# Splitting softmax maxima on VectorE ahead of a 16-bit turn, with two neighbouring changes at the stage seams

### What is the reference?

```python
x = x + L0_xattn(_layernorm(x), ctx)   # layer norms of q and ctx, softmax attention, sigmoid gate, output norm
x = x + L0_ffn(_layernorm(x))          # silu(x W1) * (x W2), gelu(. H1), gelu(. H2), W3
x = x + L1_xattn(_layernorm(x), ctx)   # plain softmax attention
x = x + L1_ffn(_layernorm(x))          # relu(x W1 + b1) W2 + b2
# in both attentions
scores = einsum('bhqd,bhkd->bhqk', q, k) * 8 ** -0.5
attn = softmax(scores, axis=-1)        # takes the maximum of each row off before the exponential
out = einsum('bhqk,bhkd->bqhd', attn, v)
```

### Which lines change?

VectorE now cuts the maxima before they are turned. Four small operations write them as three 16-bit pieces and a copy of one (`top_high`, `top_rest`, `top_middle`, `top_low`), interleaved with the layer norms' statistics; each waits for the one before it. TensorE turns the 16-bit pieces by a product with a 16-bit identity matrix, and ScalarE copies the result once into `pieces`, from which it is sent. ScalarE's spreading and rounding copies, its copy of the turned maxima and two VectorE operations go. In the second attention VectorE also closes the heads ahead of the residual sum.

With it come two other changes. At the seam into the second attention, the projections, the first unit's scores and maxima, and the norms of the first units are made inside the last chunk of the first feed-forward; the second attention's fill is shorter by two steps of products of zeros and by its first projections. At the seam out of it, the first two chunks of the last feed-forward are normalised early, the second in a bank of its own; its first chunk's second product starts by quarters, and its last chunk is turned, added and stored in two halves. The diff, cut to its core:

```diff
-        {(-2, 0): 2, (-1, 0): 2, (-1, 1): 8, (0, 0): 2, (1, 0): 2, (1, 1): 6})
+        {(0, 0): 2, (1, 0): 2, (1, 1): 6})
...
+    MEASURED = 0 if gated else 5
+    NORMALISED = 0 if gated else 3
+    SCORED = 0 if gated else 1
...
-        rounded = sb("rounded", [P, 2, P], BF16)
-        rest = sb("rest", [P, P])
-        top_t = sb("top_t", [P, P])
+        rest = sb("rest", [P, GROUPS, 2 * SETS])
...
+                if on(j + 2) and j + 2 >= READY:
+                    project(j + 2)
 
                 if j < 0:
                     turn_in(j + 3, j)
                 lead(j, 1)
-                half_step(j - 2, 1, j + 1, 0)
+                if j + 1 >= SCORED:
+                    half_step(j - 2, 1, j + 1, 0)
...
-                    pe.wait_ge(top_split, 6 * i + 1)
+                    pe.wait_ge(top_split, 4 * i + 4)
                     wait(pe, turned_taken, upto(j + 3))
                     wait(pe, out_t_ready, j - 3)
-                    nc.tensor.transpose(ps_turn[:, 0:P], top_parts[:, i % 2, :, :, :].rearrange("p g c m -> p (g c m)"),
-                                        t.ident[:, :]).then_inc(top_turned, 1)
+                    nc.tensor.matmul(ps_turn[:, 0:P], top_parts[:, i % 2, :, :, :].rearrange("p g c m -> p (g c m)"),
+                                     t.ident_16[:, :], start=True, stop=True).then_inc(top_turned, 1)
...
+            def first_scores(half):
+                half_step(-3 + half, 1 - half, 0, half)
...
-                if on(j):
-                    wait(act, top_ready, 2 * (j + 1))
-                    wait(act, top_turned, j - 1)
-                    each_part = top[:, j % 2, :, :].rearrange("p h (c m) -> p (h c) m", c=2).unsqueeze(2).to_broadcast([P, GROUPS, 4, 2 * SETS])
-                    nc.scalar.activation(top_parts[:, j % 2, :, :, :], each_part, ACT.Copy).then_inc(top_split, 1)
                 split_weights_hi(nc, t, t.opening, act, layer, j)
                 if on(j):
                     act.wait_ge(top_turned, j + 1)
-                    nc.scalar.activation(top_t[:, :], ps_turn[:, 0:P], ACT.Copy).then_inc(top_split, 1)
+                    wait(act, shift_landed[j % 2], landed(j - 2, 2, PER_TILE))
+                    nc.scalar.activation(pieces[:, j % 2, :], ps_turn[:, 0:P], ACT.Copy).then_inc(pieces_taken, 1)
...
-                if on(i):
-                    act.wait_ge(top_split, 6 * i + 2)
-                    nc.scalar.activation(rounded[:, 0, :], top_t[:, :], ACT.Copy, scale=-1.0).then_inc(top_split, 1)
-                if on(j):
-                    wait(act, top_split, 6 * j + 4)
-                    nc.scalar.activation(rounded[:, 1, :], rest[:, :], ACT.Copy, scale=-1.0).then_inc(top_split, 1)
...
+            def top_rows(i):
+                return top[:, i % 2, :, :].rearrange("p h (c m) -> p (h c) m", c=2)
+
+            def top_high(i):
+                nc.vector.tensor_copy(top_parts[:, i % 2, :, 0, :], top_rows(i)).then_inc(top_split, 1)
+
+            def top_rest(i):
+                dve.wait_ge(top_split, 4 * i + 1)
+                nc.vector.scalar_tensor_tensor(out=rest[:, :, :], in0=top_parts[:, i % 2, :, 0, :], scalar=-1.0,
+                                               in1=top_rows(i), op0=ALU.mult, op1=ALU.add).then_inc(top_split, 1)
+
+            def top_middle(i):
+                dve.wait_ge(top_split, 4 * i + 2)
+                nc.vector.tensor_copy(top_parts[:, i % 2, :, 1::2, :],
+                                      rest[:, :, :].unsqueeze(2).to_broadcast([P, GROUPS, 2, 2 * SETS])).then_inc(top_split, 1)
+
+            def top_low(i):
+                dve.wait_ge(top_split, 4 * i + 3)
+                nc.vector.scalar_tensor_tensor(out=top_parts[:, i % 2, :, 2, :], in0=top_parts[:, i % 2, :, 1, :], scalar=-1.0,
+                                               in1=rest[:, :, :], op0=ALU.mult, op1=ALU.add).then_inc(top_split, 1)
...
+                if on(j) and j >= SCORED:
+                    highest(j, 1)
                 if on(j):
-                    highest(j, 1)
+                    dve.wait_ge(top_ready, 2 * j + 2)
+                    top_high(j)
...
+                    top_rest(j)
...
+                    take_stats(i)
+                if on(j):
+                    top_middle(j)
...
+                    take_moments(i)
+                if on(j):
+                    top_low(j)
+                if on(j + 1) and j + 1 >= SCORED:
                     highest(j + 1, 0)
-                i = j
-                if on(i):
-                    dve.wait_ge(top_split, 6 * i + 3)
-                    nc.vector.scalar_tensor_tensor(out=rest[:, :], in0=rounded[:, 0, :], scalar=t.later[:, 0:1],
-                                                   in1=top_t[:, :], op0=ALU.mult, op1=ALU.add).then_inc(top_split, 1)
-                i = j - 3
...
-                    dve.wait_ge(top_split, 6 * i + 5)
-                    wait(dve, shift_landed[i % 2], landed(i - 2, 2, PER_TILE))
-                    nc.vector.scalar_tensor_tensor(out=pieces[:, i % 2, :], in0=rounded[:, 1, :], scalar=t.later[:, 1:2],
-                                                   in1=rest[:, :], op0=ALU.mult, op1=ALU.add).then_inc(top_split, 1)
...
+                    if level == 2 and last_chunk(i) and o < 2:
+                        project(o)
...
+                    if final and c == 3:
+                        pe.wait_ge(act_ready[LEVELS - 1], 4 * i + 2)
+                        first_scores(0)
...
+                if final:
+                    pe.wait_ge(act_ready[LEVELS - 1], 4 * i + 4)
+                    first_scores(1)
...
+                    if level == 2 and last_chunk(i) and o < 2:
+                        take_qk(o)
...
+                if last_chunk(j):
+                    act.wait_ge(front.in_t_done, N + 1)
+                    take_turned(0)
+                    take_turned(1)
...
+                if last_chunk(j - 1):
+                    highest(0, 0)
+                    highest(0, 1)
...
+                        if last_chunk(j) and o < 3:
+                            measure(2 + o)
+                if last_chunk(j):
+                    normalise(2)
...
+                for n in range(2):
+                    pe.wait_ge(out_taken, i + 1 + n)
+                    if n == 0:
+                        pe.wait_ge(x_done, i)
+                    for k in (2 * n, 2 * n + 1):
+                        last = nc.tensor.transpose(last_half(n)[:, k % 2 * P:(k % 2 + 1) * P], out_t[:, s, k * P:(k + 1) * P], t.ident[:, :])
+                    last.then_inc(back_done, 1)
...
+                    for part in (slice(0, UNIT), slice(UNIT, CHUNK)) if final(i) else (slice(0, CHUNK),):
+                        nc.scalar.activation(out_t[:, s, part], bank(ps_out, s)[:, part], ACT.Identity, bias=t.b2[:, 0:1]).then_inc(out_taken, 1)
...
+                if final(i):
+                    for n in range(2):
+                        rows = t.x[:, i * CHUNK + n * UNIT:i * CHUNK + (n + 1) * UNIT]
+                        dve.wait_ge(back_done, i + 1 + n)
+                        nc.vector.tensor_tensor(rows, last_half(n)[:, 0:UNIT], rows, ALU.add).then_inc(x_done, 1)
```

More of the change, by code:

```diff
@@ L334, in open_counts @@
         nc.vector.tensor_reduce(out=op.piece_row[:, b:b + 1], in_=row_of[:, :, 0:PARTS, b], op=ALU.add, axis=AX.XY)
-    for n in range(2):
-        last = nc.vector.tensor_reduce(out=t.later[:, n:n + 1], in_=row_of[:, :, n + 1:, :], op=ALU.add, axis=AX.XYZ)
-    last.then_inc(op.chain, 1)
+    nc.vector.tensor_copy(t.ident_16[:, :], t.ident[:, :]).then_inc(op.chain, 1)
 def open_values(nc, t, op, dve):
@@ L514, in bank_pair, with tensor_parts, project @@
             return ps_w[:, half * 1024:(half + 1) * 1024]
-        def tensor_program(pe):
+        def tensor_parts(pe):
+            def project(i):
+                if not gated:
+                    wait(pe, ctx_landed[i % CTX], landed(i, CTX, 1))
+                from_ctx = turned[:, i % TURNED, 1, :] if gated else ctx_in[:, i % CTX, :, :].rearrange("p k d -> p (k d)")
+                pe.wait_ge(turned_taken, i + 1)
+                wait(pe, qk_taken, i)
+                wait(pe, v_taken, upto(i - 1))
+                if gated:
+                    wait(pe, gate_exp_ready, upto(i - 1))
+                nc.tensor.matmul(ps_mid[:, 0:UNIT], wq, turned[:, i % TURNED, 0, :], start=True, stop=True)
+                nc.tensor.matmul(ps_mid[:, UNIT:2 * UNIT], wk, from_ctx, start=True, stop=True).then_inc(qk_done, 1)
             def half_step(turned_unit, turned_half, unit, half):
@@ L665, in step, with run, tensor_program @@
                     front_turn_in(nc, t, front, pe, 0, 0, ps_w[:, 0:CHUNK])
[L667 to L680, removed]
+                if not gated and j == N + 2:
+                    front_turn_in(nc, t, front, pe, 1, 1, ps_w[:, 3 * CHUNK:4 * CHUNK], own_bank=True)
+            def run():
+                if gated:
+                    open_tensor(nc, t, op, pe)
+                for j in range(-5, N + 5):
```

(114 more changed lines are left out.)

171 lines of the change are left out of this document (90 added, 81 removed).

### What did one profiled run look like?

One profiled execution on the slowest core, in us unless ns is written; L12 is line 12 of the kernel. 1 busy time (PEld: TensorE's weight loads), 2 busy tenths in 40 slices (PEclk: granted clock), 3 DMA queues, 4 the chain that ended last, 5 costly groups with the idle time before them and its releaser, 6 DMA issues.

```text
span 973.7 us, 33065 instructions
## 1 busy us (share of the span) xinstructions
PE 932.2 (96%) x12363; PEld 721.5 (74%) x12363; DVE 701.6 (72%) x1918; ACT 785.3 (81%) x1541; POOL 356.1 (37%) x543
## 2 busy tenths in 40 slices
PE   6999999999989999999999999899999999989997
PEld 3678778777668888878888887557777777658886
DVE  7789998887776766667667665366676765479985
ACT  7688888888778888888888887478888887758985
POOL 5889999997420000000000000254444442011110
PEclk9999999999999999999999999899999999999999
DMA  6333322211000000000000000022222221000111
GB/s 211 92 96 107 97 82 77 72 39 40 6 0 1 1 0 0 0 0 0 0 0 0 0 0 23 33 77 80 65 69 66 65 70 49 18 1 33 43 44 55
DMA packets 46548, 41.72 MB, mean 43 GB/s; under 512 B 24400, under 2 KB 32592, under 8 KB 46416
## 3 DMA queue, kind: packets, MB, share of 16 engines
q1 hardware_dynamic: 45216, 36.99, 12.4%
q10 hardware_dynamic: 1200, 2.90, 0.8%
HBM read 16.79 MB, written 4.19 MB: 22 GB/s over the span
## 4 chain that ended last, share of the span: by engine, by line
PE 79%; ACT 9%; issue 5%; DVE 4%; DMA 1%; ACTq 0%; SPq 0%; POOL 0%; DVEq 0%; POOLq 0%
PE ps_w L1070 15%; PE ps_w L1069 15%; PE ps_av L594 6%; PE ps_w L544 5%; ACT prob_t L692 4%; PE ps_w L541 3%; PE ps_mid L616 3%; PE ps_w L527 3%; PE ps_mid L617 3%; PE ps_turn L604 2%; ACT v_by_head L769 2%; PE ps_turn L631 2%; PE ps_mid L659 2%; PE p_ps_out L1068 2%; PE p_ps_out L1070 2%
## 5 line engine op out<-in xcount | busy, mean ns | idle before, releaser
L872 DVE TENSOR_REDUCE top<-ps_w 128x16 f32<-128x1024 f32 x128 | 155.9, 1218 | 78.9 <-PE ps_w L541 77.8
L1069 PE MATMUL ps_w<-g_h_lo,w_hi 128*128 128x512 f32 x512 | 206.2, 403 | 1.7 <-DVE g_h_lo L1304 1.7
L1070 PE MATMUL ps_w<-g_h_hi,w_hi 128*128 128x512 f32 x512 | 202.9, 396 | 0.0
L1304 DVE TENSOR_TENSOR g_h_lo<-g_h,g_h_hi 128x512 fp32r<-128x512 f32 x192 | 132.5, 690 | 87.3 <-ACT g_h_hi L1247 83.4
L133 POOL TENSOR_TENSOR front_rstd<-front_spread,minus_half 128x4 f32<-128x4 f32 x33 | 34.9, 1057 | 395.3 <-DVE front_spread L126 395.3
L541 PE MATMUL ps_w<-qk_sets,qk_t 32*64 32x256 f32 x2048 | 141.6, 387 | 0.1
L1247 ACT ACTIVATE g_h_hi<-g_h 128x512 fp32r<-128x512 f32 x192 | 121.3, 632 | 18.6 <-DVE g_h L1314 14.4
L692 ACT ACTIVATE prob_t<-ps_w 128x1024 f32<-128x1024 f32 x128 | 130.6, 1020 | 4.1 <-PE ps_w L544 4.0
L544 PE MATMUL ps_w<-qk_sets,qk_t 32*64 32x256 f32 x2048 | 132.6, 374 | 0.0
L1069 PEld LDWEIGHTS ps_w<-g_h_lo,w_hi 128*128 128x128 f32 x512 | 96.5, 189 | 25.2 <-DVE g_h_lo L1304 3.5
L1070 PEld LDWEIGHTS ps_w<-g_h_hi,w_hi 128*128 128x128 f32 x512 | 96.8, 189 | 21.4
(11 more groups left out here) (159 smaller groups left out, 2100.1 us busy)
## 6 DMA issues: line engine op xcount, KB each, us to landing
qk_sets<-qk_t SPq DMA_DIRECT2D x252, 64.0 KB, 1.9
ctx_in<-in_ctx SPq DMA_DIRECT2D x32, 128.0 KB, 2.9
ctx_in<-in_ctx_t SPq DMA_DIRECT2D x32, 128.0 KB, 2.4
out_x<-x_res SPq DMA_DIRECT2D x16, 256.0 KB, 2.0
x_res<-in_x SPq DMA_DIRECT2D x14, 256.0 KB, 3.2
shift<-pieces SPq DMA_DIRECT2D x128, 16.0 KB, 2.3
w_raw<-in_ff_weights SPq DMA_DIRECT2D x8, 256.0 KB, 3.2
w_raw<-in_ff_weights ACTq DMA_DIRECT2D x1, 768.0 KB, 8.5
```

Source lines behind the costliest of these rows:

```text
L872: nc.vector.tensor_reduce(out=top[:, i % 2, half, :], in_=bank_pair(half).rearrange("p (a q) -> p a q", q=SEQ), op=ALU.max, axis=AX.X).the ...
L1069: nc.tensor.matmul(out, w_hi, x_lo, start=first and w_lo is None, stop=False)
L1070: return nc.tensor.matmul(out, w_hi, x_hi, start=False, stop=last)
L1304: nc.vector.tensor_tensor(h_lo[level][:, o, :], h[:, o % 2, :], h_hi[level][:, o, :].bitcast(F32), ALU.subtract).then_inc(lo_ready[level], 1)
```

### How long did it take before?

| what | before |
|---|---|
| time, median of 3 runs | 972.93 us (972.12 to 976.82) |
| the profiled execution's own time | 975.65 us |
| its span | 973.7 us |
| PE busy | 932.2 us (96%) |
| ACT busy | 785.3 us (81%) |
| DVE busy | 701.6 us (72%) |
| POOL busy | 356.1 us (37%) |
| mean granted TensorE clock | 0.992 of full speed |

### Faster or slower?

Run time went down by 1.5%.

| | before | after |
|---|---|---|
| time, median | 972.52 us (972.06 to 976.82, 4 runs) | 960.62 us (957.95 to 962.71, 4 runs) |
| profiled execution's own time, and its span | 975.65, 973.7 us | 960.1, 958.2 us |

The ratio is 0.9852, with a 95% interval of 0.9823 to 0.9881: faster by 1.5%; the two medians alone give 0.988. The runs of the kernel before that stood beside the experiments have medians of 974.0 to 974.4 us.

A forecast was written before the change was run, and what follows sets the result against it. TensorE was taken to set the pace in both attentions, with other engines close behind. From 972.9 us, +3 (first attention), -7 (second), -10 (seam into it) and -5 (later seam, halved chunk) gave 954 us, range 938 to 967.

The forecast's parts named there:

- Seam into the second attention: Feed-forward's last product to first full step: 15.2 us go, about 4 and about 1 us move into the last chunk: -10 us.
- Later seam and halved last chunk: Seam out of the second attention and the last chunk done in halves: an estimated -5 us.
- First attention: Turn of the maxima waits for four small VectorE operations; operands 0.15 to 0.3 us late; +0.1 us in 27 steps: +3 us.
- Second attention: TensorE's 0.2 us wait for values goes, 0.1 us comes off the turn; 0.25 us in 30 steps: -7 us.
- The feared other side: First attention's turn 0.9 us late a step, 24 us; extra copies stall the feed-forward: 986 us; slower given 0.08.

### Why was the prediction right?

The time came out at 960.6 us; 954 us were forecast, with a range of 938 to 967. The main cause of the gain is the two seams: with the split undone and the seams kept the kernel took 959.3 us (ratio 0.986), with the split alone 973.1 us (ratio 1.000), against 960.6 us (0.985) for both. That the sum came so near is luck in part. Term by term, in one profiled execution of each kernel, the seams gave 19.1 us where 15 were forecast, and the two attentions cost 3.6 us where they were to give 4; and these executions differ by 15.5 us, where the medians differ by 11.9.

- *Seam into the second attention, forecast -10 us.* Measured -12.0. Of 25.6 us between the feed-forward's last product and the first full step I let 15 go and charged 5 for what moves into the last chunk. 12.5 went, and the charge doesn't show: from the first attention's last turn of the maxima to the feed-forward's last product the kernels take 369.3 us before and 369.4 after. It may be hidden: with the split alone this stretch took 368.1 us, and in three kernels with the new seam and the old split in the first attention 370.4 to 371.6. Of the 12.0 us the seams alone gave 10.5 and the split alone 1.2.
- *Later seam and halved last chunk, forecast -5 us.* Measured -7.1, with the seams alone -6.0: 1.2 us from the last turn to the first product of the last feed-forward (18.0 to 16.8 us), 5.1 from there to its last product (109.1 to 104.0), where waits of 1.4, 1.3 and 0.5 us for the second and third chunk and a stretch of half-speed products went and a wait of 1.0 us came, and 0.8 behind it. The forecast of 5 us was not worked out from rows.
- *First attention, forecast +3 us.* The mechanism was right, VectorE's last piece holds up TensorE's turn of the maxima, by 0.39 us; its size was too small. I took 0.12 us for each of the four operations; they take 0.15 to 0.29, and the chain from reduction to last piece grew from 2.98 to 3.63 us, by 0.65 where I had 0.48. Against that I had set 0.3 us for an earlier reduction and 0.1 for the shorter product; the reduction starts 0.27 us sooner behind the turn before it (3.82 us instead of 4.09), and nothing more came off. So the common step, from one turn of the maxima to the next, grew by 0.37 us, not 0.1. Over 22 steps that made 7.3 us; the last five, on which the forecast had also put 0.1 us each, became 2.6 us shorter in sum, which left +4.7 us. That this lies near +3 is luck.
- *Second attention, forecast -7 us: the term that was mis-sized.* The common step fell by 0.36 us, more than the 0.25 I counted, but the attention as a whole by 1.1 us. Over the 25 steady steps that would be 9 us; the long steps, which in sum lie 8.7 us above the common one and before lay 1.3, took most of it back. I had treated a step as the sum of its engines' work. At 6.4 us two other limits show.
- *The first limit in the second attention, with a measured size,* is the transfers that scatter a unit's queries and keys: they may start only when the step's last scores have freed a slot, take 2.4 us to issue and 1.9 to land; with one of the four left out TensorE's waits for them go and the second attention took 202.8 us instead of 205.3, but 7.3 of the 8.7 us stayed.
- *The second and larger limit* is a stop of TensorE that no semaphore explains. In the second attention of four kernels, from about the third step on, all 31 waits of 0.45 us or more of TensorE's weight loads for "issue" (nothing that the profile names) or for those transfers end 2.0 to 3.5 us behind a 16 KB packet on the instruction queue; about one packet in five is followed by one. Twelve of the 31 are for the transfers, and why those come behind a packet too is not shown. The long steps stand mostly at the same places in the program from kernel to kernel, and 72 instructions more at the start, which change nothing of the attention's work, moved them and made it 2.6 us shorter (204.6 to 202.0). That these are waits for instructions is the reading that fits; that a block is fetched too late was not measured by itself, and in the first attention, with the four operations back to back, six of twelve such waits end 4.7 to 5.3 us behind a packet, which the reading doesn't explain.
- *What stays open:* why the second attention gave 5.9 us with the split alone and 1.1 with the seams beside it. That the new seams shift the program against its blocks is a guess that no run tested, and in the ten kernels with the new split and the scatter on one queue it took anything from 200.1 to 206.0 us.
- The feared other side, each small operation waiting out the one before at 0.9 us a step, did not come: 0.39 us.

The Trainium skill's "Runtime: NRT & Kernel Launch", Instruction fetch mechanics, says that an engine's instructions come in blocks of 16 KiB or 256 instructions, and that the cost of crossing a boundary is "mostly hidden". The packet size agrees with this trace (1.49 MB in 91). That the cost is mostly hidden agrees in so far as four packets in five are followed by no such stop; behind the others, if the reading is right, it is not hidden: the stops are 0.5 to 1.6 us long.

In the profiled executions the change is thus a gain of 19 us in the seams (16.5 with the seams alone, 1.9 with the split alone), of 1 us in the second attention, and a loss of 5 us in the first. With the old split kept in the first attention and the new one in the second, the kernel took 953.4 us (ratio 0.980).

### What carries over to other kernels?

Work moved off one engine helps only until the chain that it joins is longer than the room before its consumer: add up the new chain from its first input to its last write, with the neighbours interleaved in it, and do that for each stage, since here the same move cost 0.37 us a step in one attention and gave 0.36 in the other. Filling and draining between stages is worth looking at first: two steps of a pipeline started inside the stage before cost little there and gave 10 to 12 us. And a step that is cut by a few per cent in many repeats may meet limits that no row showed before; look at the spread of the steps' lengths, not at their sum alone.

### What did the hardware show that I had not expected?

- In the second attention of four kernels TensorE stops 31 times for 0.5 to 1.6 us, 19 of them without a semaphore to wait for, 2.0 to 3.5 us behind one in five of the 16 KB packets on the instruction queue, and mostly at the same steps of the program.
- A transfer's issue costs the issuing engine some 0.6 us (0.59 us on SyncE after the change, 0.62 on ScalarE with half of the scatter there): two of them on ScalarE made the common step of the second attention 1.06 us longer (958.2 us of span to 989.7).
- With the four operations back to back, a cast on VectorE, 0.20 us as a rule, took 0.77 us, from 147.09 to 147.86 us, while GpSimd's sum ran from 147.07 to 147.80. The Trainium skill's "SBUF — State Buffer", SBUF: two separate sides, says that GpSimd and some VectorE operations (in a two-port mode, or with two inputs in SBUF) take a shared port pair under an exclusive lock, and that the one that comes second fully blocks. This row agrees if the cast is such an operation, which no run shows; no run here tested it by itself.
- The granted clock in the stretch from 600 to 640 us was 0.91 before and 1.00 after. Before, it was 0.50, the level of 1.2 of 2.4 GHz, from 617.5 to 620.5 and from 624.5 to 627.5 us, after TensorE had waited 0.77, 0.78 and 2.41 us at the seam; two products of zeros took 1.06 us at 617.94 and 0.60 at 631.12. So part of what the seam gave may be clock; how much was not taken apart. First before, then after (us, busy us and instructions of PE, PEld, DVE, ACT, POOL, clock, DMA share, GB/s):

```profile
600.00:640.00 40.00, 34.96 (x199) 21.99 (x197) 15.73 (x38) 18.83 (x39) 10.61 (x18) 0.91 0.14 44
```

```profile
600.00:640.00 40.00, 37.38 (x317) 26.15 (x323) 21.74 (x56) 24.67 (x50) 14.49 (x24) 1.00 0.21 65
```
